# GpSimd's late weight halves and beta additions placed anew, with a redrawn order of two streams

## The diff under test

The low halves of three of the four late weights (L1's W2 of layer 1, W1 and W2 of layer 2) are computed in 8 pieces of 256 columns each in place of 4 of 512. Their places, which were counted from the start of `forward`, become a list of step numbers of stream 0, and two casts are issued earlier. The beta addition of all four row tiles at once becomes one addition per tile, at listed steps of each stream. VectorE waits for all eight. The order of the threads is redrawn with the same number of steps, and a few places of L0 are moved: the projections of stream 0, one normalisation, one mask transposition.

```diff
@@ -76,11 +76,11 @@
 
 
 
-QK_0_AT = (-21, -12)
-V_0_AT = (-13, -8)
+QK_0_AT = (-21, -14)
+V_0_AT = (-12, -8)
 TURN_L2W_AT = 29
 SEED_AT = 36
-STAT_1_AT = -13
+STAT_1_AT = -16
 NORM_1_AT = -6
 TURN_1_AT = -3
 QK_1_AT = (2, 3, 4, 5)
@@ -88,7 +88,10 @@
 WARM_UP = 16
 WARM_TURN = 7
 RING = 4
-MASKS_0_T_AT = -17
+LATE_CASTS_AT = (20, 22, 68)
+LATE_SPLITS_AT = (23, 24, 26, 26, 29, 29, 31, 31, 36, 39, 40, 41, 42, 42, 47, 49, 82, 83, 87, 87, 87, 90, 92, 92)
+BETA_AT = ((31, 42, 44, 81), (17, 43, 63, 91))
+MASKS_0_T_AT = -19
 MASKS_1_AT = 7
 MASKS_1_T_AT = 12
 
@@ -108,11 +111,11 @@
 
 
 
-ORDER = ("22222222020020022222022202022022220202002020002222201011011011011101011001110010",
-         "10101100000100000100010111011111001111101110101011011000010110110010010101111011",
-         "10011100000100100000000010001001110111001111111011101110011010000101101100101011",
-         "00111011101011010000000000010000100001011011111011011111111001111100010010000101",
-         "0000000010100111011110110111111111010100000101000101111010101001101011111111")
+ORDER = ("20222222202002022200222222202022220002202022000220221010111010111100111010100000",
+         "01011001110001000110001011011111101110101111100011010100010101100011100101111011",
+         "10011100000010100000000011000010101111110110111011101011100100100100110110101001",
+         "10111011011011000100000010000000110000010111011101111111110011110110010010000101",
+         "0000000001101011011110101111111111010100001001000101110110101010101011111111")
 
 
 def build(nc, x, adj, Wq, Wk, Wv, Wo, attn_w, attn_b, W1, b1, W2, b2, g1, beta1, g2, beta2,
@@ -340,8 +343,9 @@
         KIND = {W_TAIL: "tail"} | {W_UP + l: "up" for l in range(L1N)} | {W_DOWN + l: "down" for l in range(L1N)}
         LOADS_TO = {W_TAIL: 2} | {blk + l: l + 1 for blk in (W_UP, W_DOWN) for l in range(L1N)}
         CASTS_TO = LOADS_TO | {W_TAIL: 1}
-        PIECES = [(W_TAIL, 2)] + [(blk, c) for blk in (W_UP, W_DOWN) + LATE
-                                               for c in range(4)]
+        HALVED = LATE[1:]
+        PIECES = [(W_TAIL, 2)] + [(blk, c) for blk in (W_UP, W_DOWN, W_UP + 1) for c in range(4)] \
+            + [(blk, c) for blk in HALVED for c in range(8)]
         SPLIT_START = [(2, 1), (5, 4), (20, 4), (37, 4)]
         SPLIT_AT = [i0 + c for i0, n in SPLIT_START for c in range(n)]
         LO_DONE = {blk: max(p for p, (b, _) in enumerate(PIECES) if b == blk) + 1 for blk, _ in PIECES}
@@ -363,8 +367,8 @@
             return k, s, HG * g + q, q, j
 
         def piece(blk, c):
-            return WH[:, blk, c * 512:c * 512 + 512], WL[:, blk, c * 512:c * 512 + 512], \
-                SLOT[blk][:, c * 512:c * 512 + 512]
+            n = 256 if blk in HALVED else 512
+            return WH[:, blk, c * n:c * n + n], WL[:, blk, c * n:c * n + n], SLOT[blk][:, c * n:c * n + n]
 
         def group_at(i, after):
 
@@ -741,12 +745,12 @@
                         last = nc.gpsimd.tensor_tensor(XL[s][:, t, :], XN[s][:, t, :], XH[s][:, t, :], ALU.subtract)
                     last.then_inc(xlo_ready[s], 1)
 
-                def shift_x(s):
-
-                    pool.wait_ge(g2_ready, 32)
-                    pool.wait_ge(y_ready[s], NT * 2)
-                    nc.gpsimd.tensor_tensor(X[s][:, :, :], X[s][:, :, :],
-                                            beta2_bc[:, L1N - 1, :].unsqueeze(1).to_broadcast([P, NT, D]), ALU.add)\
+                def add_beta(s, t):
+
+                    if t == 0:
+                        pool.wait_ge(g2_ready, 32)
+                        pool.wait_ge(y_ready[s], NT * 2)
+                    nc.gpsimd.tensor_tensor(X[s][:, t, :], X[s][:, t, :], beta2_bc[:, L1N - 1, :], ALU.add)\
                         .then_inc(shifted, 1)
 
                 def rank1(s, use):
@@ -755,21 +759,28 @@
                     lower_x(s, use)
                     yield from idle(2)
 
-                def late_weights(s, l):
-
-                    for i in range(len(forward_steps)):
-                        if (s, l, i) == (0, 0, 0):
-                            pool.wait_ge(sT_ps, LAST_TILE)
-                            cast_block(W_DOWN + 1, 0, W2[1])
-                        if (s, l, i) == (0, 0, 10):
-                            pool.wait_ge(pv_done, NT * GROUPS)
-                            pool.wait_ge(o_lo[1], 2)
-                            cast_block(W_UP + 2, 0, W1[2])
-                        if (s, l, i) == (0, 1, 0):
-                            cast_block(W_DOWN + 2, 0, W2[2])
-                        for blk, at in ((W_DOWN + 1, (0, 0, 6)), (W_UP + 2, (0, 0, 16)), (W_DOWN + 2, (0, 1, 8))):
-                            if (s, l) == at[0:2] and 0 <= i - at[2] < 4:
-                                split(blk, i - at[2])
+                def late_weights(k):
+
+                    if k == LATE_CASTS_AT[0]:
+                        pool.wait_ge(sT_ps, LAST_TILE)
+                        cast_block(W_DOWN + 1, 0, W2[1])
+                    if k == LATE_CASTS_AT[1]:
+                        pool.wait_ge(pv_done, NT * GROUPS)
+                        pool.wait_ge(o_lo[1], 2)
+                        cast_block(W_UP + 2, 0, W1[2])
+                    if k == LATE_CASTS_AT[2]:
+                        cast_block(W_DOWN + 2, 0, W2[2])
+                    for at, (blk, c) in zip(LATE_SPLITS_AT, PIECES[-3 * 8:]):
+                        if at == k:
+                            split(blk, c)
+
+                def woven(s):
+                    for k, _ in enumerate(later(s)):
+                        if s == 0:
+                            late_weights(k)
+                        for t in range(NT):
+                            if BETA_AT[s][t] == k:
+                                add_beta(s, t)
                         yield
 
                 def later(s):
@@ -781,16 +792,14 @@
                         norm(s, 2 + 2 * l, XN[s])
                         yield
                         yield from idle(1 + len(turn_steps))
-                        yield from late_weights(s, l)
+                        yield from idle(len(forward_steps))
                         norm(s, 3 + 2 * l)
-                        if l == 0:
-                            shift_x(s)
                     norm(s, 8, X[s])
                     yield from idle(2 + len(turn_steps) + len(dense_steps) + len(tail_steps) + len(elu_steps))
                     norm(s, 9, X[s])
                     yield from idle(2 + len(turn_steps) + 1 + len(rank1_steps) - 2 + len(tail_steps) + len(elu_steps))
 
-                weave(later, heads)
+                weave(woven, heads)
 
             @block.tensor
             def _(pe):
@@ -1731,7 +1740,7 @@
                         halves(s, l + 1)
                     else:
                         dve.wait_ge(rstd_ready[s], 3 + 2 * l + 1)
-                        dve.wait_ge(shifted, s + 1)
+                        dve.wait_ge(shifted, STREAMS * NT)
                         for t in range(NT):
                             last = v.scalar_tensor_tensor(X[s][:, t, :], XN[s][:, t, :], rstd[:, s, t:t + 1], X[s][:, t, :],
                                                           ALU.mult, ALU.add)
```

## What the kernel has to compute

```python
def reference(x, adj, ...):
    h = relu(layernorm(x)); x = x + L0(h)   # attention of 8 heads, mask adj, then relu(out) @ Wo
    h = relu(layernorm(x)); x = x + L1(h)   # three times:
        # scores = leaky(si[:, None] + sj[None, :] + attn_b[l]), softmax, agg = attn @ x
        # h = layernorm(x + agg) * g1 + beta1
        # x = layernorm(h + gelu(h @ W1[l] + b1) @ W2[l] + b2) * g2 + beta2
    h = relu(layernorm(x)); x = x + L2(h)   # scores = (h' attn) h'^T, softmax, elu
    h = relu(layernorm(x)); x = x + L3(h)   # leaky scores of two dot products, softmax, elu
    return x
```

## The kernel as it stood

| what | us |
|---|---|
| median of 3 runs | 445.91 (445.84 to 446.53) |
| the profiled execution | 445.84 |
| its span on the slowest core | 444.2 |
| spans of the 8 cores | 436.4 to 444.2 |
| TensorE busy | 377.4 (85%) |
| VectorE busy | 317.4 (71%) |
| ScalarE busy | 248.2 (56%) |
| GpSimd busy | 105.2 (24%) |

### Its profile

The page is one execution under the profiler, slowest core; times in us unless marked ns, Lnnn a source line. Parts: engine busy times, 40 slices in busy tenths (PEclk is TensorE's granted clock), DMA queues, the critical chain, the costliest instruction groups (busy, mean ns, idle before and its releaser), DMA issues. The chain is left out here.

```text
span 444.2 us, 7622 instructions; the slowest of 8 cores (436.4 to 444.2 us)
## 1 busy us (share of the span) xinstructions
PE 377.4 (85%) x2674; PEld 241.3 (54%) x2674; DVE 317.4 (71%) x911; ACT 248.2 (56%) x452; POOL 105.2 (24%) x126
## 2 busy tenths in 40 slices
PE   6887999999898199968848999948999998999585
PEld 5442242353236177735637666637676674758473
DVE  5896764626427955686699779689926839879877
ACT  2424456544961583533827655676655545765785
POOL 4330240323200233470225160032310202020100
PEclk9998999999999589996969999988999999999999
DMA  7457969652000040522000400000000000000002
GB/s 216 141 115 188 274 109 268 65 171 96 0 1 2 0 48 1 110 38 91 1 0 2 49 0 1 1 1 0 3 1 0 1 1 1 1 0 1 3 0 96
DMA packets 22661, 23.34 MB, mean 53 GB/s; under 512 B 7120, under 2 KB 18528, under 8 KB 22368
## 3 DMA queue, kind: packets, MB, share of 16 engines
q1 hardware_dynamic: 18288, 19.57, 16.0%
q0 software_dynamic: 4208, 3.28, 6.0%
q10 hardware_dynamic: 128, 0.02, 0.0%
HBM read 22.96 MB, written 3.15 MB: 59 GB/s over the span
## 5 line engine op out<-in xcount | busy, mean ns | idle before, releaser
L1702 DVE TENSOR_TENSOR arena<-g_full,arena 128x512 f16<-128x512 f32 x48 | 35.2, 739 | 46.1 <-ACT g_full L1381 24.1
L1381 ACT ACTIVATE arena<-U,b_col 128x512 f16<-128x512 f32 x48 | 33.0, 687 | 57.5 <-PE U L437 46.8
L418 POOL TENSOR_TENSOR rstd<-ve,minus_half 128x4 f32<-128x4 f32 x20 | 21.6, 1078 | 156.5 <-DVE mean_neg L557 156.3
L435 PE MATMUL Y<-weights_hi,arena 128*128 128x256 f16 x192 | 52.9, 276 | 4.9 <-DVE arena L1702 4.9
L1242 ACT ACTIVATE arena<-U 128x512 f32<-128x512 f32 x64 | 36.0, 596 | 36.7 <-PE U L825 36.1
L437 PE MATMUL Y<-weights_hi,arena 128*128 128x256 f16 x192 | 52.9, 276 | 0.0
L436 PE MATMUL Y<-weights_lo,arena 128*128 128x256 f16 x192 | 52.9, 276 | 0.0
L435 PE MATMUL G<-arena 128*128 128x256 f16 x160 | 44.9, 280 | 4.4 <-DVE arena L1660 2.0
L1048 PE MATMUL P<-ident,probs 128*128 128x128 f32 x160 | 26.2, 296 | 24.4 <-DVE arena L1649 16.0
L436 PE MATMUL G<-arena 128*128 128x256 f16 x160 | 44.8, 280 | 0.0
L437 PE MATMUL G<-arena 128*128 128x256 f16 x160 | 44.7, 279 | 0.0
(11 more groups left out here) (272 smaller groups left out, 916.0 us busy)
## 6 DMA issues: line engine op xcount, KB each, us to landing
arena<-in_L_gnn_W SPq DMA_DIRECT2D x5, 1024.0 KB, 7.7
weights_hi<-in_L_gnn_W POOLq DMA_DIRECT2D x6, 512.0 KB, 9.2
qk_parts<-arena SPq DMA_DIRECT2D x8, 256.0 KB, 5.8
arena<-qk_parts SPq DMA_DIRECT2D x12, 128.0 KB, 3.6
x<-in_x SPq DMA_DIRECT2D x2, 512.0 KB, 7.6
z<-in_adj SPq DMA_DIRECT2D x1, 1024.0 KB, 9.8
probs<-in_adj SPq DMA_DIRECT2D x1, 1024.0 KB, 7.0
mask_self<-in_L_gnn_W SPq DMA_DIRECT2D x1, 1024.0 KB, 14.4
```

The lines of the kernel that those rows point to most:

```text
L418: nc.gpsimd.tensor_tensor(rstd[:, s, :], ve[:, s, :], minus_half[:, :], ALU.pow)\
L435: nc.tensor.matmul(dst, ah, bh, start=start, stop=False, skip_group_check=True)
L1381: nc.scalar.activation(dst, U[c % 2][:, :], ACT.Gelu, bias=b1_col[:, l, c:c + 1]).then_inc(g_ready[s], 1)
L1702: v.tensor_tensor(GL[:, c % RING, :], G32[:, c % 2, :], GH[:, c % RING, :], ALU.subtract)\
```

## Measured

The kernel now needs 1.8% less time.

The kernel after took 438.06 us (437.12 to 438.35, 4 runs), the kernel before 445.88 us (445.84 to 446.53, 4 runs): a ratio of 0.982, 95% interval 0.9807 to 0.9833, or 7.8 us less. The profiled execution took 438.1 us, its slowest core 436.6 us.

The account below looks back on a forecast made before the run. The prediction took TensorE to bound the kernel, busy 377.4 of 444.2 us. Half of 8 us at one place plus 1 us elsewhere gave 445.9 - 5 = 441 us, range 433.5 to 448 us.

Parts of the forecast that it names:

- TensorE's idle time is what can be won: Whole kernel: TensorE is busy 377.4 of 444.2 us; its idle time and the half clock after an idle stretch can be won.
- The estimate of 3 us: TensorE after its 4.90 us idle stretch: doubled times until 207.66 us, over 5.9 us, cost some 3 us.
- The place holds about 8 us: Near 192 to 208 us: GpSimd's block stretches VectorE's operations, TensorE idles 4.90 us, then runs slow; about 8 us, upper bound.
- I count half of the 8 us: Of the place's 8 us only half is counted as gain, since part of the contention comes back elsewhere.
- The term of 4 us: The counted half of the 8 us upper bound at the place between 192 and 208 us.
- 1 us for the second beta addition and the new order elsewhere: Outside the main place: another 1 us gained from the second beta addition and the new order.
- the finer and spread pieces: GpSimd's blocks of about 5 us cut into pieces of about 0.6 us and spread, with no added arithmetic.
- The way to the other side: Finer pieces meet VectorE's chains more often, 0.5 to 1 us each; redrawn order idles 4 us: 449 us; slower had 0.22.

## Afterwards

### Why the prediction came out as it did

Forecast were 441 us, 5 us less; measured were 438.06 us, 7.8 us less. The time lay in the range, the direction was right, and the size of the gain was too small.

**The main cause.** Before, GpSimd's block of four low-half pieces, delayed by a late transfer, ran from 192.04 to 197.13 us on the slowest core with the beta addition of 2.33 us behind it, and both met VectorE's chain of dot products that TensorE waits for. The change makes the block start 7.8 us ahead of this chain and lets all but two small pieces finish there. With all of GpSimd's late pieces and beta additions cut to 8 columns and the order of the kernel before kept, it took 437.74 us, a ratio of 0.9827 (0.9801 to 0.9853). With GpSimd's new places alone, in the old order, it took 438.68 us, 0.9841 (0.9814 to 0.9868); the whole change has 0.982 (0.9807 to 0.9833). So the change is worth what the collision cost, within the intervals.

**TensorE's idle time is what can be won: held.** On the slowest core 4.90 us of idleness near 200 us went away, and TensorE's granted clock from 190 to 220 us rose from 0.89 to 0.95. One reading was loose: the prediction called the times after the idle stretch doubled. What doubled is the distance from one product's start to the next, 0.21 us in place of 0.11; the duration of a product rose from 0.27 to 0.42 us. The estimate of 3 us rests on the first and stands.

**The place holds about 8 us: held, as the price on the slowest core.** That was 4.90 us of idle TensorE and 3 us of half clock after it, traced to VectorE's stretched operations and its wait for rstd (one over the standard deviation, from GpSimd). The stage between the two streams' fourth normalisations fell from 31.89 to 23.43 us, by 8.5 us; with the late work cut away in the old order it was 23.92 us, 8.0 us less. The mean over the eight cores fell by 4.7 us only, from 28.12 to 23.42 us.

**"I count half of the 8 us": this step failed.** It was the discount for contention that would come back elsewhere. Hardly any of its cost did: cutting the late work away in the kernel after as well gave 437.26 us, 0.9815 (0.9784 to 0.9847), which isn't distinct from the kernel after. VectorE's busy time fell by 6.1 us. Contention did move with the pieces: beside the eight that now start at 164.63 us, dot products of 0.42 us take 0.89 us. But VectorE has slack there, and TensorE waited for nothing between 162 and 192 us. The term of 4 us should have been about 8. That 4 us is close to the mean saving over the cores, 4.7 us, is chance: the prediction reasoned from the slowest core.

**"1 us for the second beta addition and the new order elsewhere": the size was about right.** From the end of the stage to the end of the kernel it was 1.4 us less on the slowest cores, 1.1 us in the mean of the eight. With the pieces moved and the two beta additions left, TensorE's later wait for VectorE stayed at 7.38 us; with both moved, in the same order, it was 5.77 us.

**What the prediction took to be one fixed cost depends on the core.** The stage took 25.7 us on the three luckiest cores before and 31.89 us on the unluckiest, and the wait for the weights went from 6.59 to 9.87 us among the eight. What decides is whether the block starts ahead of the stage or behind it: 1.1 us ahead on one of the lucky cores, 2.1 us behind on the unluckiest. The prediction read one core, the slowest, which was right for the metric, but it could not have said that the luckiest had only 2.3 us of this stage to lose.

**Which part of the change acts was read too simply.** The prediction named the finer and spread pieces, which in fact still run back to back. What acts most is when the block starts. Issuing the two transfers earlier and nothing else, with whole-width pieces, gave 0.989 (0.9869 to 0.9911), 4.9 us. With all other new places and that one transfer at its old step it was 0.984 (0.9813 to 0.9867), 7.1 us; but there, too, the block came earlier against VectorE's chain, 1.2 to 4.0 us ahead of it on all cores, as less stood ahead of the transfer in GpSimd's queue. At an equal distance, 1.2 us ahead, the stage took 25.2 us with the fine pieces and 25.7 us with the whole ones. The beta additions moved alone gave 0.9999 (0.9975 to 1.0023): the multiplication was no longer stretched, but two additions came ahead of rstd on GpSimd, and VectorE waited 2.79 us for it. The pieces and transfers moved without them gave 0.9909 (0.9873 to 0.9944).

**The way to the other side, a new idle stretch of 4 us from the redrawn order, didn't come.** The new order with GpSimd's old places took 440.04 us, 0.9878 (0.9848 to 0.9908). It too gained by the collision: it put all four earlier pieces ahead of stream 1's normalisation in GpSimd's queue, so that the next transfer was issued at 171.44 us in place of 181.36 us.

Why the transfer lands at different times on different cores was not tried and stays open, and so does what finer pieces would save where the block starts behind the chain.

### What to carry to other kernels

Where the metric is the slowest of several cores, compare the cores of one run first: if one stage takes 25.7 us on some and 31.9 us on others, whatever differs there, here the landing of a transfer, is what the metric pays for. Work of a helper engine that has slack still has to be placed: GpSimd ran its operations in the order written, so what stands ahead of a small operation that the main chain needs counts as well as what overlaps it (two additions ahead of rstd: 2.79 us of waiting), and a transfer queued behind a wait starts as late as that wait ends (181.36 us in place of 171.44 us). A run that restores a step number need not restore the time: check in its trace when the operation ran against the chain that it is to meet. Don't halve an upper bound by habit for contention that may return; look first whether the stages that take the work over have room, as from 160 to 190 us here, where TensorE was fully busy and VectorE for 17.6 of 30 us.

### What the runs showed of the hardware

**A VectorE operation is held for about one GpSimd operation, not slowed in proportion.** Beside pieces of 512 columns, 1.27 us each, dot products of 0.42 us took 1.37 us, 0.95 more. Beside pieces of 256 columns they took 0.88 us (with the pieces and transfers moved and the beta additions left), 0.46 more. Beside the beta addition of 1024 columns, one operation took 2.23 us in place of 0.16. Halving the pieces halved what one operation can lose.

**Not every VectorE operation is held.** The scalar_tensor_tensor at line 1722 of the kernel before reads one tensor from PSUM, the memory that TensorE writes, and one from SBUF, the main on-chip memory. The view of its instructions in the kernel before (duration in ns: least, median, most):

```profile
L1722 DVE SCALAR_TENSOR_TENSOR arena<-Y,mv,g_bc x24: 470/476/479, 191.4 to 368.7; 128x256 f32<-128x256 f32 x24
```

Its first four ran from 191.41 us, partly beside the block, on core 4 wholly beside it (190.57 to 192.22 us), and none of the 24 took over 479 ns on any core, while the dot products, with both inputs in SBUF, were held. The Trainium skill, page "SBUF — State Buffer", section "Who interferes with whom", says that a VectorE instruction with two SBUF inputs contends with a GpSimd instruction that reads SBUF, that one with at most one SBUF input outside the two-port modes doesn't, and that the port pair the two share is an exclusive lock. The trace agrees: 0.42 to 1.37 us for the one kind, 470 to 479 ns for the other.

**The same transfer landed at different times on different cores,** with waits from 6.59 to 9.87 us in the kernel before; from its issue to the start of the block that needs it 7.4 to 10.7 us passed.

**An idle stretch of 1.42 us left TensorE's clock at its upper level** (first product 0.28 us), while after 4.90 us the products took 0.40 to 0.42 us, the lower of its two levels (1.2 and 2.4 GHz), for 5.9 us. In between it went either way: after 2.70 us the granted clock stayed at 1.00 from 200 to 204 us on core 5, after 2.71 us it was 0.63 in the same stretch on core 1, and the stage took 27.44 and 28.89 us.
